# Fetching one gathered tile of every sixth block row by row from SyncE instead of GpSimd

### What does this kernel compute?

```python
h = jnp.maximum(_layernorm(x), 0.0)
Qv, Ku = h @ W_Q.T, h @ W_K.T
score = jnp.einsum('md,md->m', Qv[dst], Ku[src]) * (1.0 / np.sqrt(128))
score = score * jnp.exp(-edge_weight)
order = jnp.lexsort((-score, dst))                 # per destination, best first
keep = rank_in_segment(order) < 16
w = where(keep, exp(score - segment_max), 0); alpha = w / segment_sum(w)
agg = segment_sum(alpha[:, None] * (h[src] @ W_msg.T), dst)
out = x + relu(h @ W_self.T + agg)
```

### What was edited?

Blocks 14, 20, ..., 92 (14 blocks) "lend" tile 14. For them GpSimd issues no gather of that tile. SyncE loads the tile's 128 source indices from a copy of `src` in DRAM into one partition of the on-chip memory, six iterations ahead of the block; then, in its iterations b-4 to b-1, it loads four indices at a time into registers and issues one DMA of 512 bytes for each row, 32 rows in an iteration. The copy of `src` is made by three DMAs ahead of the loop. Whoever waits for the landing of tile 14 waits, for these blocks, on a semaphore that counts 128 rows.

```diff
+    TL = 14
+    LENT = list(range(14, B - 3, 6))
+    SHARES = [(0, 32), (32, 64), (64, 96), (96, 128)]
...
+    SRCT = nc.dram_tensor("SRC_table", [1, MP], i32, kind="Internal").ap()
...
         def landed(eng, b, t):
             if b >= 0:
+                if t == TL and b in LENT:
+                    n = LENT.index(b)
+                    eng.wait_ge(s_es[n % 2], 16 * 128 * (n // 2 + 1))
+                    return
                 k = t % AHEAD
-                eng.wait_ge(s_gp[k], 16 * ((1 if k < 2 else 2) * b + t // AHEAD + (0 if k == 1 else 1)))
+                lent = sum(c < b for c in LENT) if k == TL % AHEAD else 0
+                eng.wait_ge(s_gp[k], 16 * ((1 if k < 2 else 2) * b + t // AHEAD + (0 if k == 1 else 1) - lent))
...
+            for p, q in RUNS:
+                eng.dma_start(SRCT[0, 0:M].rearrange("(p r) -> p r", r=RUN)[p:q, :], src2[p:q, :]).then_inc(s_sc, 16)
+            eng.dma_start(SRCT[0, M:MP].rearrange("(t e) -> t e", e=128), src[0:CAP].rearrange("(t e) -> t e", e=128)).then_inc(s_sc, 16)
+            row = [eng.alloc_register(f"row{k}") for k in range(4)]
+
+            def lent_list(b):
+                q = LENT.index(b) % 2
+                eng.wait_ge(s_sc, 48)
+                r = eng.value_load(alrow[0:1, b:b + 1], min_val=0, max_val=M)
+                eng.dma_start(srow[q], SRCT[0:1, bass.ds(r + TL * 128, 128)]).then_inc(s_sr[q], 16)
+
+            def lent_rows(b, p0, p1):
+                k = LENT.index(b)
+                q = k % 2
+                if p0 == 0:
+                    eng.wait_ge(s_sr[q], 16 * (k // 2 + 1))
+                    PM.wait(eng, b - NE, "agg3")
+                    AC.wait(eng, b - NE, "cp")
+                for p in range(p0, p1, 4):
+                    eng.load(row, srow[q][0:1, p:p + 4])
+                    for i in range(4):
+                        eng.dma_start(Et[b % NE][p + i:p + i + 1, TL * 128:(TL + 1) * 128],
+                                      H[bass.ds(eng.snap(row[i], min_val=0, max_val=N - 1), 1), :]).then_inc(s_es[q], 16)
+
             for j in range(B):
+                if j + 6 in LENT:
+                    lent_list(j + 6)
                 if j + LEAD + 2 < B:
                     meta(j + LEAD + 2)
                 if j + 3 < B:
                     load_h(j + 3)
                 if j + 3 < B:
                     spread(j + 3)
+                for i, (p0, p1) in enumerate(SHARES):
+                    if j + 4 - i in LENT:
+                        lent_rows(j + 4 - i, p0, p1)
                 load_x(j)
                 if j >= 2:
                     store(j - 2)
...
-                    gather(b, t, s_g if t == 1 else s_gp[t % AHEAD])
+                    if t != TL or b not in LENT:
+                        gather(b, t, s_g if t == 1 else s_gp[t % AHEAD])
```

More of the change, by code:

```diff
@@ L128, in gnn_kernel @@
         rbf = sb("rbf", [1, 128])
-        alrow = sb("alrow", [1, 128], i32)
+        alrow_ = sb("alrow", [33, 128], i32)
+        alrow = alrow_[0:1, :]
         alf = sb("alf", [1, 128])
-        cprow = sb("cprow", [1, 128], i32)
+        cprow_ = sb("cprow", [33, 128], i32)
+        cprow = cprow_[0:1, :]
+        srow = [a[32:33, :] for a in (alrow_, cprow_)]
         MR = [sb(f"MR{q}", [128, 128]) for q in range(NM)]
@@ L240, in gnn_kernel @@
         s_er = sem("s_er")
+        s_sc = sem("s_sc")
+        s_sr = [sem(f"s_sr{q}") for q in range(2)]
+        s_es = [sem(f"s_es{q}") for q in range(2)]
         s_gp = [sem(f"s_gp{k}") for k in range(AHEAD)]
```

### What did one profiled run look like?

The page is one execution under the profiler, slowest core; times in us unless marked ns, Lnnn a source line. Parts: engine busy times, 40 slices in busy tenths (PEclk is TensorE's granted clock), DMA queues, the critical chain, the costliest instruction groups (busy, mean ns, idle before and its releaser), DMA issues.

```text
span 2037.0 us, 48361 instructions
## 1 busy us (share of the span) xinstructions
PE 1412.0 (69%) x15213; PEld 1310.1 (64%) x15214; DVE 1485.6 (73%) x5020; ACT 1058.6 (52%) x3280; POOL 1492.5 (73%) x1577
## 2 busy tenths in 40 slices
PE   0057888887677767767677776777776777677776
PEld 0046877776676667667666675666776766567675
DVE  5668888887676777767767677777686777767766
ACT  2666566665554545545455454545554455455553
POOL 5675777777777777777777777777777777777772
PEclk9967888888888888888888888879878788988878
DMA  6932333333323323233232332323323233332321
GB/s 198 278 116 72 114 101 101 102 103 100 102 88 99 101 86 102 89 98 102 85 102 86 99 97 90 102 87 100 102 87 100 86 101 92 96 101 88 97 74 31
DMA packets 120706, 206.66 MB, mean 101 GB/s; under 512 B 32268, under 2 KB 75922, under 8 KB 120252
## 3 DMA queue, kind: packets, MB, share of 16 engines
q0 software_dynamic: 50192, 103.42, 18.0%
q1 hardware_dynamic: 69627, 97.27, 14.7%
q10 hardware_dynamic: 626, 2.84, 0.4%
HBM read 186.96 MB, written 16.44 MB: 100 GB/s over the span
## 4 chain that ended last, share of the span: by engine, by line
DVE 28%; PE 25%; issue 17%; DMA 13%; ACT 4%; POOL 4%; POOLq 1%; ACTq 1%; DVEq 0%
DVE s L888 7%; PE pS L1276 7%; PE pU L1269 6%; DMA X<-H_table,idx 5%; DVE Dm L912 5%; DMA E<-H_table,idx 4%; DMA Z<-H_table,idx 4%; PE pT L1233 3%; PE pG L1233 3%; DVE D L784 3%; PE pS L1233 3%; DVE X L883 3%; PE pT L1244 2%; POOL E L606 2%; ACT OT L1115 2%
## 5 line engine op out<-in xcount | busy, mean ns | idle before, releaser
L606 POOL DMA_INDIRECT X<-H_table,idx x662 | 627.9, 948 | 203.2 <-issue 159.2
L1142 ACT ACTIVATE X<-OT,w 128x125 f32<-128x125 bf16 x1792 | 530.0, 386 | 41.8 <-DVE w L966 41.8
L606 POOL DMA_INDIRECT E<-H_table,idx x437 | 414.7, 949 | 147.2 <-issue 114.0
L1115 ACT ACTIVATE OT<-pT 128x512 bf16<-128x512 f32 (+1 forms) x500 | 274.7, 549 | 417.8 <-PE pT L1244 404.8
L606 POOL DMA_INDIRECT Z<-H_table,idx x403 | 382.1, 948 | 123.3 <-issue 97.5
L1244 PE MATMUL pT<-identb,O 125*128 125x128 bf16 x1800 | 206.4, 239 | 249.0 <-DVE X L883 215.7
L1244 PEld LDWEIGHTS pT<-identb,O 125*128 125x128 bf16 x1800 | 133.0, 106 | 296.4 <-issue 232.5
L1233 PE MATMUL pG<-G,O 125*128 125x128 bf16 x3600 | 304.6, 245 | 0.0
L888 DVE TENSOR_REDUCE s<-X 128x8 f32<-128x1024 f32 x200 | 268.3, 1342 | 0.0
L1233 PEld LDWEIGHTS pG<-G,O 125*128 125x128 bf16 x3600 | 266.1, 112 | 0.1
L1276 PE MATMUL pS<-Dm,OT 128*128 128x145 bf16 x1800 | 212.1, 302 | 0.0
(11 more groups left out here) (196 smaller groups left out, 2426.9 us busy)
## 6 DMA issues: line engine op xcount, KB each, us to landing
rawi<-D_table SPq DMA_DIRECT2D x50, 576.0 KB
ewt<-D_table SPq DMA_DIRECT2D x50, 576.0 KB
X<-H_table,idx POOLq DMA_INDIRECT x662
E<-H_table,idx POOLq DMA_INDIRECT x437
Z<-H_table,idx POOLq DMA_INDIRECT x403
hb<-H_table SPq DMA_DIRECT2D x100, 62.5 KB
xb<-in_x SPq DMA_DIRECT2D x100, 62.5 KB
out<-ob SPq DMA_DIRECT2D x100, 62.5 KB
```

Source lines behind the costliest of these rows:

```text
L606: return eng.indirect_dma_start(out=Et[q][:, t * 128:(t + 1) * 128], out_offset=None, in_=x if b < RAW else H, in_offset=bass.IndirectOffs ...
L1115: AT.mark(eng.activation(OT[b % 3][:, q0[g]:q0[g] + GQ[g], :].rearrange("p t n -> p (t n)"), pT[:, 0:GQ[g] * 128], ACT.Copy), b, f"T{g}")
L1142: last = eng.activation(weighted(c)[:, t * 128:t * 128 + NB], OT[c % 3][:, t, 0:NB], ACT.Copy, scale=w[:, t:t + 1])
```

### How fast was the old version?

| | |
|---|---|
| median of three runs | 2036.12 us (2035.02 to 2037.79) |
| the profiled execution: its own time, its span | 2038.8 us, 2037.0 us |
| busy PE / DVE / ACT / POOL | 1412.0 / 1485.6 / 1058.6 / 1492.5 us |
| granted TensorE clock, mean | 0.851 |
| indirect gathers of GpSimd seen (L606) | 1502 from h, 948 ns each |
| DMA, share of 16 engines: GpSimd's queue, SyncE's queue | 18.0%, 14.7% |

### What happened to the run time?

Run time went up by 5.0%.

| | before | after |
|---|---|---|
| median | 2036.84 us (8 runs) | 2139.75 us (8 runs) |
| ratio | | 1.0499, 95% interval 1.0488 to 1.0511: slower |
| span of the profiled execution | 2037.0 us | 2138.6 us |
| granted TensorE clock, mean | 0.851 | 0.831 |

The account below looks back on a forecast made before the run. The prediction took GpSimd's gathers to bound the main stretch, with SyncE's added work off the path: 2036 - 17.5 for 14 gathers + 2 for small costs = 2021 us. It predicted 2022 us, range 2016 to 2130.

Parts of the forecast that it names:

- GpSimd bounds the kernel and a gather is worth 1.25 us: Main stretch: GpSimd's gathers follow one another every 1.25 us without waits; 14 fewer gathers save 17.5 us in all.
- small costs: Tile 14's remaining waits, perhaps 0.1 us each, and the src copy ahead of the loop: 2 us added.
- The cost of the rows on SyncE: SyncE's lent-row work: 32 x 0.40 + 8 x 0.6 = 18 us a share, plus 4.6 us ordinary work an iteration.
- slack of 3 us: Lent tile's deadline: 3 us of slack behind the some 87 us until VectorE needs tile 14.
- The rows come just in time: Four SyncE iterations with shares take 90 us, against some 87 us until VectorE needs tile 14, plus 3 us slack.
- The room that SyncE has over six blocks: SyncE over six blocks: 72 + 28 = 100 us of work in 119 us, so it keeps up on the whole.
- The strongest way to the other side: Rows cost 0.45 to 0.5 us, land 10 to 20 us late, engines stall in 14 blocks: 2130 to 2270 us; slower 0.43.

### Why was the prediction wrong?

The prediction was 2022 us, faster; the kernel took 2139.75 us against 2036.84 us. The main cause: SyncE delivers the 128 rows of a lent tile too late, and VectorE, and then GpSimd, which bounds the kernel, wait for them: VectorE 150.2 us and GpSimd 98.2 us in the 14 lent blocks. With the same rows spread over five iterations of SyncE instead of four, and only in blocks from 26 on, the kernel took 2027.32 us, 0.9938 times the kernel before (0.9921 to 0.9955).

**GpSimd bounds the kernel and a gather is worth 1.25 us: right.** In the kernel before, GpSimd made 478 gathers in the 600 us from 1000 us on, one every 1.26 us, so it waited for almost nothing there. The chain that ended last names it little (4%); what shows the bound is that with no row late, 12 gathers taken away gave 13.0 us, of the 15 us that 12 x 1.25 makes. The prediction had set 2 us against the gain for small costs, and 2 us are missing.

**The cost of the rows on SyncE: near, and a little low.** The prediction took 0.40 us for a row, 0.6 us for a register load, 18 us for a share of 32 rows (its terms make 17.6) and 22.6 us for an iteration. Measured were 0.42 to 0.43 us a row, start to start, 17.9 us for a share without its first load, so some 18.5 us with it, and 23.1 to 23.8 us an iteration. A load of four registers took 0.56 us in the median. Over four iterations that makes 93 us instead of 90, which nearly uses up the slack of 3 us that the next step counted on. The Trainium skill, page "DMA: Bandwidth & Descriptors", section "Latency and other measured facts", gives a floor of about 600 ns for `tensor_load`. The trace comes near it and below it, with a median of 557 ns and 304 ns for the shortest.

**"The rows come just in time": the step that failed.** The prediction set 90 us of work for four iterations against 87 us until VectorE needs the tile, and let a slack of 3 us make up the difference. At block 50 the four iterations take from 1029.4 us, when SyncE had issued the store of the iteration before, to 1122.3 us, 93 us; VectorE could use the tile 1.0 us later, a term that the sum did not have. VectorE was ready for it 85.6 us after that start and not 87, so it waited 8.3 us, and 9.4 us in the mean of the 13 lent blocks behind the first. A slack of 3 us cannot absorb it: GpSimd, which bounds the kernel and cannot catch up, waited for the rows 3.9 us in the mean of these blocks. The net cost was 4.3 us for a lent block, with the 1.25 us of the saved gather already taken off (with only the 12 blocks from 26 on, the kernel took 52 us more than the one before). The room that SyncE has over six blocks, 100 us of 119 in the prediction, did not help: it lay in the two iterations without rows.

**A second step was missing: the first lent block is unlike the others.** Near block 14 the kernel before finishes a block in about 16 us, not 20, and GpSimd may run about two blocks ahead of the others: the kernel allows it a lead of 79 gathers at the start and 3.4 fewer with each block, which leaves 32 at block 14 and none from block 24 on. Both make the rows later: VectorE waited 27.4 us for them and GpSimd 47.0 us, since in block 15 it waits for tile 14 of block 14 to have landed before it gathers tile 6. In the stretch from 180 to 470 us it made 191 gathers instead of 228, some 46 us. So one of 14 blocks made near half of the loss. With five iterations and block 14 still lent, GpSimd waited 36.9 us there and nowhere else for rows, and the kernel took 1.0111 times the kernel before (1.0091 to 1.0132). The prediction counted only when VectorE needs the tile, and not when GpSimd does.

**The transfers themselves did not slow the gathers.** With all 1,792 rows fetched into a buffer that nobody reads, and every tile gathered as before, the kernel took 1.0122 times as long (1.0105 to 1.0139), and a gather took 949 ns as ever. With the same bytes in half as many DMAs, which leaves out half of the rows and copies the others twice, it took 1.0004 times as long (0.9994 to 1.0013). The first of these also shows a cost that the prediction did not have: SyncE issues the node rows of later blocks behind the row DMAs, and TensorE waited 24.3 us for them, near the 26 us that this kernel lost. In the changed kernel that wait and the wait for the rows lie over each other, so how much of the 103 us each would cost alone was not parted.

**The strongest way to the other side was named, and came true in part by luck.** The prediction gave 2130 to 2270 us for rows 10 to 20 us late, if a row cost 0.45 to 0.5 us. The time, 2139.75 us, lies at the low end, and the mechanism is the one named: VectorE and then GpSimd stood still in each of the 14 blocks. But a row cost 0.42 to 0.43 us and no more, VectorE waited 9.4 us in most blocks, and such a block lost 4.3 us net, where 2130 us needs 6.6 us for each. The total came into the range only because the first lent block alone lost some 46 us, which this rival did not have.

### What carries over to other kernels?

Work that is handed to an idle queue has a deadline, and the queue's mean load says nothing of it: add up its iterations from the first piece to the last landing, against the shortest time that the consumers leave, at the start of the loop as well as in its middle. Where the engine that bounds the kernel runs ahead of the others, ask when it needs the data itself, for a wait there is lost for good. What else the queue issues moves back with every piece put ahead of it, and can become late in its turn.

### What did the runs show of the hardware?

- A DMA of one row of 512 bytes with its source row in a register takes 0.42 to 0.43 us of SyncE's time, start to start, of which 0.228 us is the DMA instruction itself. SyncE spends 4 x 17.9 = 72 us, the first load of each share not counted, on 128 rows that GpSimd gathers in 1.25 us.
- SyncE's last row was issued at 1122.1 us and VectorE, which waited for these rows, ran at 1123.28 us: 1.2 us from issue to use. Over all 14 lent tiles VectorE ran 1.0 to 1.2 us after the instruction of the last row had ended. The Trainium skill, page "SBUF — State Buffer", section "The DMA setup-cost knee", gives a roughly fixed 2 us for every transfer; here the measurement is shorter, and it decides.
- Some 1,800 one-row DMAs beside the gathers left a gather's duration at 947 to 950 ns, as the mean of each row buffer.
